# The first attention of a fused three-block kernel starts among its own qkv tiles; rotation generators join its loop, and a serial elimination is spread differently

## The diff under test

- The chain takes two steps in each of the 14 steps of the first attention's loop (three before), three beside the first qkv tiles, and one in each of the 12 steps of the attention loop of the layer that follows (none before).
- Only four qkv tiles are made ahead of the loop, the other four in its first two steps. The two gate sums, two modulations and the generators that stood between qkv and loop now stand in its third to fifth steps. The exponential's parts begin at the loop's sixth step and end in its last.
- The tokens are permuted so that two tiles form a unit. A score product takes two tokens in 32 rows, with q and k laid into buffers padded with zeros, so a tile has 64 score products where it had 128. ScalarE writes q and k into those buffers in three copies a tile (one before), VectorE transposes q and k once for two tiles, and GpSimd clears the buffers at the start.

The core of the diff (buffer places, the value products' indexing and the semaphores are left out):

```diff
-CH_START, CH_QKV, CH_MOD, CH_GATES = 3, 1, 3, 1
-CH_L1 = 0
-
-QZW = 2 * HEADS
-QZ = (TOK + 1) * QZW
-VPW = (DH + 1) * QZW
+CH_START, CH_L1 = 3, 1
+UNITS = T // 2
+
+QW, KW = 2 * HEADS * TOK, HEADS * TOK
+VPW = (DH + 1) * 2 * HEADS
 
 EXPM = 5 + SQUARINGS
+EXPM_AT = {5: (0,), **{e + 4: (e,) for e in range(2, EXPM)}}
...
+        qpad = kexp_flat[:, 0:UNITS * QW].rearrange("p (u n) -> p u n", u=UNITS)
+        KP0 = UNITS * QW
+        kpad = kexp_flat[:, KP0:KP0 + UNITS * KW].rearrange("p (u n) -> p u n", u=UNITS)
+        KD0 = KP0 + UNITS * KW
+        kd = kexp_flat[:, KD0:KD0 + 2 * KW].rearrange("p (i n) -> p i n", i=2)
...
-            def rotation_generators():
-                pe.wait_ge(ld_rot, 16)
-                for r in range(2):
-                    for kc in range(2):
-                        k = C + 1 - kc
-                        for q in range(B):
-                            col = (r * B + q) * 512
-                            mm = pe.matmul(ps[32 * q:32 * q + 32, r, :], sT[0:k, kc, :], rotw[0:k, kc, col:col + 512],
-                                           start=kc == 0, stop=kc == 1)
-                    mm.then_inc(v_ps, 1)
-                    if r == 0:
-                        chain(1)
+            def rotation_generators(r):
+                pe.wait_ge(ld_rot[r], 16 * (1 + r))
+                for kc in range(2):
+                    k = C + 1 - kc
+                    for q in range(B):
+                        w = rotw1[kc] if r else rotw0[:, kc]
+                        mm = pe.matmul(ps[32 * q:32 * q + 32, 3 + r, :], sT[0:k, kc, :], w[0:k, q * 512:(q + 1) * 512],
+                                       start=kc == 0, stop=kc == 1)
+                mm.then_inc(v_ps, 1)
...
                 if e == 0:
-                    pe.wait_ge(gate_sb, T)
-                    pe.wait_ge(gseq_sb, NB)
-                    pe.wait_ge(ada_sb, NB)
+                    pe.wait_ge(v_sb, 2)
                     pe.wait_ge(a_ready, 1)
                     pair_products(EX0, mat(A), mat(A), steps)
                 elif e == 1:
                     pe.wait_ge(ex_act, 1)
+                    pe.wait_ge(gate_sb, T)
...
-                for t in range(QKV_FIRST[n]):
-                    if t == (1 if n == 1 else 0):
+                for t in range(QKV_FIRST[n] if n else HT):
+                    if t == (1 if n == 1 else 0) and n or n == 0 and t == 2:
                         ln_transpose(2 * n, 1)
                     project_qkv(t)
-                    if n == 0 and t >= HT:
-                        chain(CH_QKV)
-                if n == 0:
-
-                    pe.wait_ge(ld_const, 16 * 5)
-                    pe.wait_ge(qkv_sb, T)
-                    gates_by_sequence(0)
-                    modulation(1)
-                    gates_by_sequence(1)
-                    rotation_generators()
-                    modulation(2)
-                    gates_by_sequence(2)
+                    if n == 0 and t >= 1:
+                        chain(1)
 
                 na = n - 1
...
                 def head_scores(t):
 
-                    pe.wait_ge(qk_heads, t + 1)
-                    if t < 2:
-                        pe.wait_ge(v_sb, 2)
-                    else:
+                    u, e = divmod(t, 2)
+                    pe.wait_ge(qk_heads, u + 1)
+                    if t >= 2:
                         pe.wait_ge(sub_done, t - 1)
-                    kt = kd[:, t % 2].rearrange("p (t h) -> p t h", h=HEADS)
-                    for m in range(HEADS):
-                        for tau in range(2):
-                            tok = m // 2 * 4 + tau * 2 + m % 2
-                            col = tok * QZW + HEADS * (1 - tau)
-                            for c in range(B):
-                                row = slice(TOK * c, TOK * c + DH)
-                                mm = pe.matmul(ps[TOK * c:TOK * c + TOK, t % 2, m * HEADS:(m + 1) * HEADS],
-                                               qz[row, t % 2, col:col + QZW], kt[row, tok, :],
-                                               start=tau == 0, stop=tau == 1)
+                    for i in range(HEADS):
+                        pair = HEADS * e + i
+                        for c in range(B):
+                            row = slice(TOK * c, TOK * c + TOK)
+                            mm = pe.matmul(ps[row, t % 2, i * HEADS:(i + 1) * HEADS],
+                                           qz[row, u % 2, pair * TOK:(pair + 1) * TOK],
+                                           kd[row, u % 2, pair * HEADS:(pair + 1) * HEADS], start=True, stop=True)
                     mm.then_inc(s_ps, 1)
...
+                def beside_heads(st):
+
+                    if st == 2:
+                        pe.wait_ge(ld_const, 16 * 5)
+                        pe.wait_ge(qkv_sb, T)
+                        gates_by_sequence(0)
+                        modulation(1)
+                        rotation_generators(0)
+                        rotation_generators(1)
+                    elif st == 3:
+                        gates_by_sequence(1)
+                        modulation(2)
+                        gates_by_sequence(2)
+                    elif st == 4:
+                        pe.wait_ge(gseq_sb, NB)
+                        pe.wait_ge(ada_sb, NB)
                         for i in range(T):
                             spread_gates(i)
-                            chain(share(CH_GATES, i, T))
+
+                for st in range(0 if n else ATT0):
+                    chain(1)
+                    if st < 2:
+                        project_qkv(HT + 2 * st)
+                    if 0 <= st - 6 < T:
+                        head_project(st - 6)
+                    if 0 <= st - 2 < T:
+                        head_scores(st - 2)
+                    if st < 2:
+                        project_qkv(HT + 2 * st + 1)
+                    beside_heads(st)
+                    for e in EXPM_AT.get(st, ()):
+                        expm(e, 0)
                     chain(1)
                     if 0 <= st - 5 < T:
-                        head_project(st - 5)
-                    if 0 <= st - 1 < T:
-                        head_scores(st - 1)
-                    chain(1)
-                    if 0 <= st - 1 < EXPM:
-                        expm(st - 1, 0)
-                    chain(1)
-                    if 0 <= st - 4 < T:
-                        head_values(st - 4)
+                        head_values(st - 5)
+                    if st == 5:
+                        expm(1, 0)
                     if st == ATT0 - 2:
                         ln_transpose(2 * n + 1, 0)
...
+                def split_q(u):
+
+                    v.wait_ge(qkv_sb, 2 * u + 2)
+                    if u >= 2:
+                        v.wait_ge(s_ps, 2 * u - 2)
+                    v.transpose(qz[:, u % 2].rearrange("p (t w) -> p w t", w=TOK),
+                                qpad[:, u].rearrange("p (w d) -> p w d", d=TOK)).then_inc(q_heads, 1)
+
+                def split_k(u):
+
+                    if u >= 2:
+                        v.wait_ge(s_ps, 2 * u - 2)
+                    v.transpose(kd[:, u % 2].rearrange("p (t h) -> p h t", h=HEADS),
+                                kpad[:, u].rearrange("p (h d) -> p h d", d=TOK)).then_inc(qk_heads, 1)
...
+                def beside_heads(st):
+
+                    if st == 2:
+                        v.wait_ge(ld_const, 16 * 5)
+                        v.tensor_scalar(kscale[:], kmask[:], gb[:, 2:3], None, ALU.mult)
+                        v.tensor_scalar(kbias[:], kmask[:], gb[:, 3:4], None, ALU.mult)
+                        modulation(1)
+                    elif st == 3:
+                        modulation(2)
+                    elif st == 4:
                         v.wait_ge(ld_v, 32)
                         v.tensor_tensor(A, A2, sgn[:].unsqueeze(1).to_broadcast([P, PAIRS, R]), ALU.mult).then_inc(a_ready, 1)
                         v.wait_ge(a_ready, 1)
                         for p in range(2):
                             ins = v.tensor_copy(eye_pair[R * p:R * p + R, :], ident[R * p:R * p + R, R * p:R * p + R])
                         link(ins)
-                    elif st - 1 < EXPM:
-                        expm(st - 1)
+
+                for st in range(0 if n else ATT0):
+                    chain(1)
+                    if st < T:
+                        if st % 2 == 0:
+                            split_q(st // 2)
+                        else:
+                            split_k(st // 2)
+                    if 0 <= st - 3 < T:
+                        shift_scores(st - 3)
+                    if 0 <= st - 4 < T:
+                        normalise_probs(st - 4)
+                    if 0 <= st - 6 < T:
+                        gate1(st - 6)
+                    if 0 <= st - 3 < T:
+                        split_v(st - 3)
+                    chain(1)
+                    beside_heads(st)
+                    for e in EXPM_AT.get(st, ()):
```

(181 more changed lines are left out.)

22 lines of the change are left out of this document (9 added, 13 removed).

## What the kernel has to compute

```python
# block 0: attention among the 16 heads of one token, 9 features a head
x = x + gate_msa * attention_over_heads(modulate(layernorm(x)))      # q, k, v: x @ qkv_w + qkv_b
x = x + gate_mlp * (gelu(modulate(layernorm(x)) @ fc1 + b1) @ fc2 + b2)
# block 1: attention among the 32 tokens of a sequence, layernorm on q and k, then an MLP as above
# rotation: U from qr(P) (144 x 64), R = expm(A), A antisymmetric from silu(cond) @ W.T + b (64 x 64 per sequence)
U, _ = qr(P)
z = x @ U
x = x + (z @ R - z) @ U.T
# block 2: attention among tokens, no q and k norm, then an MLP
```

## Where the time went without the edit

| what | value |
| --- | --- |
| measured time, median of 2 runs | 535.38 us (533.07 to 537.68) |
| the profiled execution's own time | 536.79 us |
| its span in the trace | 534.9 us |
| TensorE matmul busy (PE) | 402.9 us, 75% |
| TensorE weight load busy (PEld) | 283.6 us, 53% |
| VectorE busy (DVE) | 301.1 us, 56% |
| ScalarE busy (ACT) | 129.6 us, 24% |
| GpSimd busy (POOL) | 90.7 us, 17% |
| mean granted TensorE clock | 0.764 of full speed |
| chain of waits, shares of the span | PE 62%, DVE 25%, issue 8%, ACT 3% |

### Profiler output for the unedited kernel

One profiled execution on the slowest core, in us unless ns is written; L12 is line 12 of the kernel. 1 busy time (PEld: TensorE's weight loads), 2 busy tenths in 40 slices (PEclk: granted clock), 3 DMA queues, 4 the chain that ended last, 5 costly groups with the idle time before them and its releaser, 6 DMA issues.

```text
span 534.9 us, 14339 instructions
## 1 busy us (share of the span) xinstructions
PE 402.9 (75%) x6129; PEld 283.6 (53%) x6129; DVE 301.1 (56%) x1152; ACT 129.6 (24%) x230; POOL 90.7 (17%) x173
## 2 busy tenths in 40 slices
PE   4599947665877777552999969568599937987797
PEld 3555626665776666541445844345446724455437
DVE  6544156787764447887346765887530163576311
ACT  1021112200101212110232003676222305573230
POOL 3100401111011001100003324501201113042102
PEclk9896555666557777655699568679889958799799
DMA  9704600000000000000000030000000000000001
GB/s 210 160 1 114 132 28 4 4 4 4 4 4 4 4 6 3 1 3 0 0 1 2 1 87 1 0 1 2 2 1 1 1 0 0 1 2 2 0 1 44
DMA packets 9215, 11.24 MB, mean 21 GB/s; under 512 B 5241, under 2 KB 7937, under 8 KB 9073
## 3 DMA queue, kind: packets, MB, share of 16 engines
q1 hardware_dynamic: 7948, 9.67, 7.8%
q10 hardware_dynamic: 1204, 0.66, 0.6%
HBM read 9.22 MB, written 1.11 MB: 19 GB/s over the span
## 4 chain that ended last, share of the span: by engine, by line
PE 62%; DVE 25%; issue 8%; ACT 3%; POOL 2%; DVEq 0%; POOLq 0%; ACTq 0%
PE ps L264 11%; PE ps L265 9%; PE ps L367 7%; PE ps L277 5%; PE ps L686 5%; PE ps L524 5%; PE ps L342 3%; PE ps L579 3%; PE ps L428 2%; PE ps L542 2%; PE ps L566 1%; DVE fcol L756 1%; PE ps L353 1%; PE ps L425 1%; DVE xn L881 1%
## 5 line engine op out<-in xcount | busy, mean ns | idle before, releaser
L1346 POOL TENSOR_TENSOR x<-x,delta 128x144 f32<-128x144 f32 x48 | 23.7, 495 | 182.6 <-DVE delta L1051 123.2
L264 PE MATMUL ps<-xmT,w 128*128 128x512 f32 (+1 forms) x60 | 35.8, 681 | 10.4 <-DVE xmT L902 10.4
L686 PE MATMUL ps<-w,hT 128*128 128x144 f32 (+1 forms) x240 | 38.5, 325 | 0.0
L524 PE MATMUL ps<-kexp 9*32 9x16 f32 x2048 | 28.0, 201 | 13.2 <-issue 13.2
L686 PEld LDWEIGHTS ps<-w,hT 128*128 128x128 f32 (+1 forms) x240 | 35.7, 219 | 2.3 <-issue 2.2
L1320 ACT ACTIVATE hT<-ps 128x512 f32<-128x512 f32 (+1 forms) x30 | 17.9, 596 | 76.9 <-PE ps L265 76.9
L277 PE MATMUL ps<-M,ident 64*64 64x64 f32 (+31 forms) x128 | 16.6, 256 | 26.1 <-DVE M L759 26.1
L277 PE MATMUL ps<-W,ident 64*64 64x66 f32 x128 | 19.5, 295 | 21.7 <-DVE W L759 21.2
L1210 ACT COPY qkv<-ps 128x432 f32<-128x432 f32 x24 | 12.2, 518 | 92.5 <-PE ps L265 92.5
L524 PEld LDWEIGHTS ps<-kexp 9*32 9x32 f32 x2048 | 26.3, 138 | 15.3 <-issue 14.7
L265 PE MATMUL ps<-xmT,w 128*128 128x512 f32 (+1 forms) x60 | 34.2, 654 | 0.0
(11 more groups left out here) (184 smaller groups left out, 858.3 us busy)
## 6 DMA issues: line engine op xcount, KB each, us to landing
kexp<-rot_w_dram SPq DMA_DIRECT2D x1, 2560.0 KB, 18.2
w<-fc_w_dram SPq DMA_DIRECT2D x6, 360.0 KB, 5.9
hT<-ada_w_dram SPq DMA_DIRECT2D x3, 540.0 KB, 6.1
wq<-qkv_w_dram SPq DMA_DIRECT2D x3, 270.0 KB, 5.3
x<-x_in_dram ACTq DMA_DIRECT2D x1, 576.0 KB, 7.8
out_dram<-x SPq DMA_DIRECT2D x2, 288.0 KB, 2.4
v_scratch<-vexp SPq DMA_DIRECT2D x8, 64.0 KB, 1.8
EG<-v_scratch SPq DMA_DIRECT2D x2, 256.0 KB, 4.4
```

Source lines behind the costliest of these rows:

```text
L264: pe.matmul(dst, lhs(0, k0), rhs(0, k0), start=True, stop=False)
L524: mm = pe.matmul(ps[TOK * c:TOK * c + TOK, t % 2, m * HEADS:(m + 1) * HEADS], qz[row, t % 2, col:col + QZW], kt[row, tok, :], start=tau == ...
L686: mm = pe.matmul(ps[:, FC2_BANK[t % 2], 0:D], hT[0:rows, m, t * P:(t + 1) * P], w2[0:rows, s, m, :], start=m == 0, stop=m == MC - 1)
L1346: g.tensor_tensor(x[:, t, :], x[:, t, :], delta[:, t % 4, :], ALU.add).then_inc(done, 1)
```

## Expected

It took TensorE's products to bound the first loop until the chain paced its last three or four steps, and VectorE to bound the next layer's loop. 535 - 45 + 27 gave about 517 us, range 500 to 532 us.

## Timing with the edit

Faster: a run takes 7.1% less time than it did.

The kernel after takes 499.02 us (median of 11 runs, 495.09 to 502.12) against 537.31 us for the kernel before: a ratio of 0.9292, 95% interval 0.9258 to 0.9325. That is 38 us less.

A forecast was written before the change was run, and what follows sets the result against it.

The forecast's parts named there:

- the sum for the first loop and its run-up: First attention's loop and the work ahead of it: run-up, score and chain savings, less tail squarings, together about 45 us saved.
- the halved score products: First attention's loop: halving 128 score products of 4.5 us a tile saves about 2.3 us a tile, 18 us in eight.
- the chain steps taken out: First loop: 14 fewer, at most 42 us, mostly hidden behind TensorE's products until the last three or four steps; 15 us taken.
- the run-up's overlap: Ahead of the first loop: generators, modulations and gates move into loop steps with VectorE work, about 15 us off.
- The cost in layer one: Next layer: twelve chain steps add about 24 us to its VectorE-bound attention loop, six more about 3 us to its MLP.
- The tail: End of the first loop: the exponential now ends in the last step, so 5.6 us squarings replace the chain as filling.
- The forecast of a slower kernel: First loop gains only 25 us, twelve steps cost 2.97 us each, MLP clock stays half: 546 us; slower by over 2%, 0.09.

## Looking back

### Why the prediction was right in direction and wrong in size

The forecast was 517 us with a range of 500 to 532 us; the kernel takes 499.02 us. That it would be faster, that the first attention's loop would gain and that layer one, the next, would give part of it back were right. The step that failed is the sum for the first loop and its run-up (modulations, gates and generators ahead of it): about 45 us was forecast, and they end 67.0 us earlier (186.0 us against 253.0). Two of its terms were too small, the halved score products (18 us) and the chain steps taken out (15 us); a third, the run-up's overlap (15 us), was too large and hid part of that.

**The main cause is the halved score products.** With each product issued twice in the kernel after, the time rose from 499.0 to 525.1 us; with half of them left out of the kernel before, it fell from 537.4 to 520.1 us. So they are worth 17 us alone and 26 us beside the other changes, of 38 us in all. The forecast was 18 us, half of one tile's 4.5 us for each of eight tiles. But the score products of the kernel before cost 28.0 us of busy time and 13.2 us of gaps, 5.2 us a tile, and in the kernel after 14.7 and 1.8 us: over eight tiles 41.2 us became 16.5, or 24.7 us less. Halving the instructions removed nearly all of the gaps instead of half of them. The gaps' times point to the fetch of instructions, though no run varied it: in the kernel before, all 14 gaps of TensorE in that loop that no semaphore explains end 1.21 to 1.55 us after a 16,384 byte packet of the instruction queue. In the kernel before, leaving half out freed about as much, but the loop ended only 17.5 us earlier, since TensorE then waited 5.9 us longer for the chain, the serial elimination on VectorE (42.0 us against 36.1).

**The chain's respacing was mis-sized in the loop, and it gains little or nothing in total.** The forecast took 15 us for 14 chain steps fewer, holding that most hide behind TensorE's products until the last three or four steps. They didn't hide: of the 36.1 us that TensorE waited for the chain's rows, 16.8 us fell in about the last four steps and 19.3 us before them. Respacing alone ended the first loop 25.4 us earlier, and undoing it in the kernel after ended it 24.1 us later. The cost in layer one, forecast at 27 us, was 21.7 us with respacing alone, 27.1 us by undoing it and 28.1 us in the whole change. That the last is so near is partly luck: 24 us were forecast for the attention loop, where it is 20.9, and 3 us for the MLP, where it is 7.2. In the whole time respacing alone gained 5 us in the kernel before (532.1 us against 536.8), and undoing it in the kernel after gained 5 us too (494.2 us against 499.0, where the intervals overlap). So the gain in the first loop was paid for in the next layer.

**The run-up's overlap was over-sized.** The forecast took 15 us because VectorE was nearly idle there (1.99 us busy of 15). Putting the run-up back ahead of the loop cost 8 us (507.4 us against 499.0). In the kernel after, the generators' step still has TensorE busy for all of 14.60 us and VectorE for 3.39, so little ran beside it; and when the run-up leaves the loop, TensorE waits 15 us longer for the chain's rows (21.6 us against 6.7) but loses the run-up's products.

**The tail was held to be filled by squarings of 5.6 us**, the last products of the matrix exponential. They are there, but one of 128 matmul records takes 4.02 us where it took 5.57 to 6.38 elsewhere; the clock granted from 153 to 186 us is 0.95 of full speed, nearly all at 2.4 GHz.

**The forecast of a slower kernel** at 546 us rested on a first loop that gains only 25 us and on chain steps that keep TensorE at half clock in the MLP behind layer one's loop. Neither came about: the granted clock of that MLP was 0.95 before (388 to 424.3 us) and 0.94 after (341.5 to 385 us). It was layer one's loop itself that fell, from 0.81 (340 to 388 us) to 0.60 (272 to 341.5 us); in the kernel after with the respacing undone it is 0.76 (293 to 341.2 us).

**What stays open.** Half scores and the respaced chain together end the first loop of the kernel before 46.6 us earlier, and the run-up adds 8.0; some 12 us of the 67.0 were not separated. Candidates are the fewer transposes of k, the exponential's later places and the faster clock at the end, none of which was tried alone.

### What to carry to other kernels

Count the instructions of a dense run of small products and add the unexplained gaps inside it to its price: packing two tokens into one product saved 13.4 us of busy time and 11.4 us of gaps here. A serial chain that is moved out of a loop that waits for it into another loop can be paid for there in full, so price both loops before counting the gain of the first; 24 to 25 us came out of one and 22 to 27 us went into the other. And look at which engine is free in a step before filling it: the run-up that holds TensorE full was worth 8 us of the 15 expected when it was moved beside other work.

### What the runs showed that was not expected

- Short products don't execute as fast as their busy time says when they come in long runs: in the kernel with scores issued twice, blocks of 128 matmul records with their weight loads execute in 1.25 to 1.91 us, but the next block starts 3.73 us after their start; the gaps stand at multiples of 128 records, and 13 of its 14 unexplained gaps end 1.27 to 1.51 us after an instruction packet of 16,384 bytes has ended.
- The granted clock differs from stretch to stretch: 0.65 from 130 to 211 us in the kernel before, with scores and squarings interleaved; 0.95 from 153 to 186 us in the kernel after, where the squarings run without scores. There a squaring of 128 matmul records took 4.02 us; the one that began at 143.58 us, right behind the last scores, took 6.38 us. The missing scores alone don't give this: in the kernel before, a squaring well behind the last scores (203.15 us) took 5.94 us, and in the kernel after with the chain's third step put back they took 5.25 to 6.33 us, at a granted clock of 0.80 from 157 to 200 us.
